# Last expert tiles shared by two experts' halves of 128 rows: 136 tiles in place of 144

## The edit

Experts' rows are counted in halves of 128. All tiles but the last eight are of one expert as before; an expert's last rows take a tile of their own only if there are more than 128 of them. If there are 1 to 128, they are an odd half. The last eight tiles hold two halves each, each half with an expert of its own, so up to 16 odd halves find a place. `TILES` is then 136. The last eight tiles (mixed tiles) have two loads of 128 rows on SP, twelve pairs of matmuls of 128 columns in `up` and twelve pairs with the weights of either expert in `down`, eight Gelus of 128 columns, and two small operations in the head on DVE. PE, ACT and DVE run 15 turns in their loops (PE) and have the last 16 tiles unrolled, eight plain and eight mixed; in the plain ones the experts come from the packed words, in the mixed ones from a word for two tiles (`halves_of`). The halves' first rows, experts and words are computed by DVE between `turn_experts` and the credits of the buffers.

```diff
-TILES = (TOKENS * K + E * (SLOTS - 1)) // SLOTS + 1
...
+TILES = (TOKENS * K // P + E) // 2
...
+            def loaded(eng, h, q):
+
+                mixed = isinstance(h, int) and h >= FIRST_HALF
+                eng.wait_ge(rows_in[q], FIRST_HALF * 16 + (h - FIRST_HALF + 1) * 32 if mixed else h * 16 + 16)
...
+            def halves_of(eng, k):
+
+                four = eng.value_load(half_words[0:1, k // 2:k // 2 + 1], min_val=0, max_val=E ** 4 - 1)
+                return [[eng.snap(four // E ** (2 * j + s) % E, min_val=0, max_val=E - 1) for s in range(2)] for j in range(2)]
...
+                    sp.wait_ge(halves_set, 1)
+                    for k in range(TURN):
+                        n, h, q = tile(LAST, k)
+                        sp.wait_ge(turned.sem, turned.free(n, GROUP))
+                        sp.wait_ge(match_ready.sem, match_ready.free(n, GROUP))
+                        for i in range(2):
+                            at = sp.value_load(half_row[0:1, 2 * k + i:2 * k + i + 1], min_val=0, max_val=E * REGION + P)
+                            sp.dma_start(rows2[q][:, i, :], dispatch[bass.ds(at, P), :]).then_inc(rows_in[q], 16)
...
+                        slots = (slice(0, SLOTS),) if len(e) == 1 else (slice(0, P), slice(P, SLOTS))
                         for part in range(2):
                             act.wait_ge(up_psum.sem, up_psum.done(n, part))
                             act.wait_ge(h_ready.sem, h_ready.free(n, 2, part))
                             apart(act)
                             for cc in range(2 * part, 2 * part + 2):
-                                ins = act.activation(act_h[u][:, cc, :], psU[u][:, cc, :], ACT.Gelu,
-                                                     bias=b1T[:, bass.ds(e * FC + cc, 1)], scale=unscale[:, 0:1])
+                                for i, at in enumerate(slots):
+                                    ins = act.activation(act_h[u][:, cc, at], psU[u][:, cc, at], ACT.Gelu,
+                                                         bias=b1T[:, bass.ds(e[i] * FC + cc, 1)], scale=unscale[:, 0:1])
                             ins.then_inc(gelu_ready.sem, 1)
...
+                        elif k + 2 < 2 * TURN:
+                            if k == TURN - 2:
+                                act.wait_ge(halves_set, 1)
+                            if k % 2 == 0:
+                                pair = halves_of(act, k + 2 - TURN)
+                            gelu(*tile(LAST, k + 2 - TURN), pair[k % 2])
+                        weigh_y(*tile(LAST - 1 + k // TURN, k % TURN))
...
-                        hi, lo = xT16[u][:, 0, :], xT16[u][:, 1, :]
+                        slots = (slice(0, SLOTS),) if len(e) == 1 else (slice(0, P), slice(P, SLOTS))
                         for cc in range(FC):
                             if cc % 2 == 0:
                                 pe.wait_ge(gelu_ready.sem, gelu_ready.free(n, 2, cc // 2))
-                            wh = weights_of(W1S, 0, e, cc)
-                            wl = weights_of(W1S, 1, e, cc)
-                            pe.matmul(psU[u][:, cc, :], wh, hi, start=True, stop=False)
-                            pe.matmul(psU[u][:, cc, :], wh, lo, start=False, stop=False)
-                            ins = pe.matmul(psU[u][:, cc, :], wl, hi, start=False, stop=True)
+                            for i, at in enumerate(slots):
+                                hi, lo = xT16[u][:, 0, at], xT16[u][:, 1, at]
+                                wh = weights_of(W1S, 0, e[i], cc)
+                                wl = weights_of(W1S, 1, e[i], cc)
+                                pe.matmul(psU[u][:, cc, at], wh, hi, start=True, stop=False)
+                                pe.matmul(psU[u][:, cc, at], wh, lo, start=False, stop=False)
+                                ins = pe.matmul(psU[u][:, cc, at], wl, hi, start=False, stop=True)
                             if cc % 2:
...
-                            wh = weights_of(W2S, 0, e, cc)
-                            wl = weights_of(W2S, 1, e, cc)
+                            wh = [weights_of(W2S, 0, e[s % len(e)], cc) for s in range(2)]
+                            wl = [weights_of(W2S, 1, e[s % len(e)], cc) for s in range(2)]
                             rows_of = [slice(s * P, (s + 1) * P) for s in range(2)]
                             for s in range(2):
-                                pe.matmul(psY[s][:, 0:D], h_hi[u][:, cc, rows_of[s]], wh, start=(cc == 0), stop=False)
+                                pe.matmul(psY[s][:, 0:D], h_hi[u][:, cc, rows_of[s]], wh[s], start=(cc == 0), stop=False)
                             for s in range(2):
-                                pe.matmul(psY[s][:, 0:D], h_hi[u][:, cc, rows_of[s]], wl, start=False, stop=False)
+                                pe.matmul(psY[s][:, 0:D], h_hi[u][:, cc, rows_of[s]], wl[s], start=False, stop=False)
                             for s in range(2):
-                                ins = pe.matmul(psY[s][:, 0:D], h_lo[u][:, cc, rows_of[s]], wh, start=False, stop=(cc == FC - 1))
+                                ins = pe.matmul(psY[s][:, 0:D], h_lo[u][:, cc, rows_of[s]], wh[s], start=False, stop=(cc == FC - 1))
...
+                    pe.wait_ge(halves_set, 1)
+                    for k in range(2 * TURN):
+                        if k < TURN and k % GROUP == 0:
+                            e = experts(pe, (LAST - 1) * (TURN // GROUP) + k // GROUP)
+                        if k + 3 < 2 * TURN:
+                            turn(*tile(LAST - 1 + (k + 3) // TURN, (k + 3) % TURN))
+                        if k >= TURN and k % 2 == 0:
+                            pair = later
                         if k + 2 < TURN:
-                            up(*tile(LAST, k + 2), one_expert(pe, LAST * TURN + k + 2))
-                        down(*tile(LAST, k), one_expert(pe, LAST * TURN + k))
+                            up(*tile(LAST - 1, k + 2), [e[k % GROUP + 2]])
+                        elif k + 2 < 2 * TURN:
+                            if k % 2 == 0:
+                                later = halves_of(pe, k + 2 - TURN)
+                            up(*tile(LAST, k + 2 - TURN), later[k % 2])
+                        if k < TURN:
+                            down(*tile(LAST - 1, k), [e[k % GROUP]])
+                        else:
+                            down(*tile(LAST, k - TURN), pair[k % 2])
...
-                    v.tensor_scalar(fill_i[:, STAGES - 1, :], base[:, NB, :], float(SLOTS - 1), None, ALU.add).then_inc(c.sem, c.step())
+                    v.tensor_scalar(fill_i[:, STAGES - 1, :], base[:, NB, :], float(P - 1), None, ALU.add).then_inc(c.sem, c.step())
...
-                    v.tensor_scalar(all_groups[:], end_at[0:1, SPANS - 1:], float(GROUP - 1), None, ALU.add).then_inc(c.sem, c.step())
-                    v.wait_ge(c.sem, c.now())
-                    v.tensor_single_scalar(all_groups[:], all_groups[:], 2, ALU.logical_shift_right).then_inc(groups_set, 1)
+
+                    v.tensor_scalar(odd_i[:], base[:, NB, :], float(P - 1), None, ALU.add).then_inc(c.sem, c.step())
+                    v.tensor_scalar(past_full[:], end_at[:, SPANS - 1:], -float(LAST * TURN), 0.0, ALU.add, ALU.max).then_inc(c.sem, c.step())
+                    v.wait_ge(c.sem, c.now())
+                    v.tensor_single_scalar(odd_i[:], odd_i[:], 7, ALU.logical_shift_right).then_inc(c.sem, c.step())
+                    v.tensor_scalar(past_full[:], past_full[:], 2.0, None, ALU.mult).then_inc(c.sem, c.step())
+                    v.wait_ge(c.sem, c.now())
+                    v.tensor_copy(odd_at[:], odd_i[:]).then_inc(c.sem, c.step())
+                    v.wait_ge(c.sem, c.now())
+                    v.scalar_tensor_tensor(odd[:], fill[:, STAGES, :], -2.0, odd_at[:], ALU.mult, ALU.add).then_inc(c.sem, c.step())
+                    v.tensor_scalar(odd_jump[:, 0, :], fill[:, STAGES, :], float(SLOTS), -float(E * REGION), ALU.mult, ALU.add).then_inc(c.sem, c.step())
+                    v.tensor_scalar(odd_jump[:, 1, :], iota_e[:], -float(E - 1), None, ALU.add).then_inc(c.sem, c.step())
+                    v.wait_ge(c.sem, c.now())
+                    v.tensor_tensor_scan(odd_at[:], one_at[:, 0:E], odd[:], 0.0, ALU.mult, ALU.add).then_inc(c.sem, c.step())
+                    v.tensor_tensor(odd_jump[:], odd_jump[:], odd[:].unsqueeze(1).to_broadcast([P, 2, E]), ALU.mult).then_inc(c.sem, c.step())
+                    v.wait_ge(c.sem, c.now())
+                    v.tensor_scalar(odd_at[:], odd_at[:], past_full[:, 0:1], None, ALU.add).then_inc(c.sem, c.step())
+                    v.wait_ge(c.sem, c.now())
+                    v.tensor_tensor(half_is, half_n[:, 0, :].unsqueeze(2).to_broadcast([P, 2 * TURN, E]),
+                                    odd_at[:].unsqueeze(1).to_broadcast([P, 2 * TURN, E]), ALU.is_equal).then_inc(c.sem, c.step())
+                    v.wait_ge(c.sem, c.now())
+                    for a in range(2):
```

(33 more changed lines are left out.)

81 lines of the change are left out of this document (51 added, 30 removed).

## The program it belongs to

```python
x = x + layernorm(attn(layernorm(x)))                       # 16 x 512 x 128, float32
logits = -dist2(x_n, keys) + x_n @ rw.T + rb                # x_n = layernorm(x)
topv, topi = top_k(logits, 4); w = softmax(topv)
hidden = gelu(x_n @ w1[e].T + b1[e])                        # 128 -> 512, for each chosen expert e
exp_out = hidden @ w2[e].T + b2[e]                          # 512 -> 128
x = x + layernorm(sum over the 4 chosen of w * exp_out)
```

## Baseline

| | us |
|---|---|
| median of 3 runs (lowest to highest) | 880.84 (880.16 to 884.67) |
| the profiled execution | 880.86 |
| its span | 879.1 |
| PE busy in the span | 739.8 (84%) |
| DVE busy | 730.2 (83%) |
| ACT busy | 602.3 (69%) |
| POOL busy | 594.7 (68%) |
| POOL's `dispatch` DMAs, 256 | 254.2, mean 0.99 |
| POOL's `expert_out` DMAs, 288 | 300.2, mean 1.04 |

### One profiled run, no edit

One profiled execution on the slowest core, in us unless ns is written; L12 is line 12 of the kernel. 1 busy time (PEld: TensorE's weight loads), 2 busy tenths in 40 slices (PEclk: granted clock), 3 DMA queues, 4 the chain that ended last, 5 costly groups with the idle time before them and its releaser, 6 DMA issues.

```text
span 879.1 us, 27064 instructions
## 1 busy us (share of the span) xinstructions
PE 739.8 (84%) x6997; PEld 573.1 (65%) x6998; DVE 730.2 (83%) x2515; ACT 602.3 (69%) x1507; POOL 594.7 (68%) x593
## 2 busy tenths in 40 slices
PE   4788888888888644999999999999999999988950
PEld 2555455545554432888888888888888898875420
DVE  5468898888888864989898999998999999985994
ACT  5655565555645431988988898888889898882252
POOL 2005777777777777777777777777777766664762
PEclk9678998899889755999999999999999999999985
DMA  9901111111111113443333323333333322257932
GB/s 274 310 3 41 58 58 58 62 57 58 59 58 62 55 57 101 141 144 123 99 97 95 98 95 96 99 96 95 99 96 96 100 89 77 73 175 264 384 95 72
DMA packets 92379, 93.83 MB, mean 107 GB/s; under 512 B 13074, under 2 KB 72059, under 8 KB 92329
## 3 DMA queue, kind: packets, MB, share of 16 engines
q1 hardware_dynamic: 74080, 57.31, 22.1%
q0 software_dynamic: 17568, 35.77, 11.1%
q10 hardware_dynamic: 680, 0.22, 0.1%
HBM read 50.87 MB, written 44.45 MB: 108 GB/s over the span
## 4 chain that ended last, share of the span: by engine, by line
PE 50%; DVE 22%; issue 11%; ACT 9%; POOL 3%; DMA 3%; ACTq 1%; DVEq 0%; SPq 0%; POOLq 0%
PE bank L943 6%; PE psU L1062 6%; PE psU L1064 5%; PE psU L1063 5%; PE bank L1078 5%; PE bank L1080 5%; PE bank L1082 5%; PE bank L1046 3%; POOL expert_out L581 3%; PE bank L968 2%; DMA expert_out<-xproj,back 2%; DVE outs L1251 2%; ACT outs L725 2%; DVE hT L1492 2%; ACT xT L819 2%
## 5 line engine op out<-in xcount | busy, mean ns | idle before, releaser
L581 POOL DMA_INDIRECT expert_out<-xproj,back x288 | 300.2, 1042 | 103.4 <-issue 79.4
L573 POOL DMA_INDIRECT dispatch<-rows_all,place x256 | 254.2, 993 | 99.3 <-issue 76.8
L1078 PE MATMUL bank<-W2S,hT 128*128 x1152 | 158.6, 219 | 4.9 <-issue 2.1
L1062 PE MATMUL psU<-xT,W1S 128*128 128x256 f16 x576 | 158.5, 275 | 4.1 <-issue 1.2
L1080 PE MATMUL bank<-W2S,hT 128*128 x1152 | 158.8, 219 | 0.0
L1082 PE MATMUL bank<-W2S,wctx 128*128 x1152 | 158.3, 219 | 0.0
L1063 PE MATMUL psU<-xT,W1S 128*128 128x256 f16 x576 | 157.8, 274 | 0.0
L1064 PE MATMUL psU<-xT,W1S 128*128 128x256 f16 x576 | 157.7, 274 | 0.0
L819 ACT ACTIVATE xn<-psU,b1T,unscale 128x256 f32<-128x256 f32 x288 | 139.7, 564 | 25.4 <-DVE wctx L1494 10.4
L819 ACT ACTIVATE xT<-psU,b1T,unscale 128x256 f32<-128x256 f32 x288 | 139.6, 564 | 16.8 <-issue 7.5
L1494 DVE SCALAR_TENSOR_TENSOR wctx<-xn,scales,hT 128x512 f16<-128x512 f32 x144 | 108.3, 752 | 5.1
(11 more groups left out here) (283 smaller groups left out, 1344.2 us busy)
## 6 DMA issues: line engine op xcount, KB each, us to landing
rows<-dispatch SPq DMA_DIRECT2D x144, 144.0 KB
W1S<-expert_out SPq DMA_DIRECT2D x6, 1024.0 KB, 13.0
expert_out<-xproj,back POOLq DMA_INDIRECT x288
W1S<-in_L_ffn_w_dram SPq DMA_DIRECT2D x8, 512.0 KB, 7.6
W2S<-in_L_ffn_w_dram SPq DMA_DIRECT2D x8, 512.0 KB, 8.7
dispatch<-rows_all,place POOLq DMA_INDIRECT x256, 2.3
W2S<-expert_out SPq DMA_DIRECT2D x4, 1024.0 KB, 14.6
out_dram<-X SPq DMA_DIRECT2D x16, 256.0 KB, 2.3
```

What stands on the lines that cost most here:

```text
L573: pool.indirect_dma_start(dispatch[:, :], bass.IndirectOffsetOnAxis(ap=place[u][:, j * K + k:j * K + k + 1], axis=0), rows[u][:, j, :], No ...
L581: pool.indirect_dma_start(expert_out[:, :], bass.IndirectOffsetOnAxis(ap=back[q][:, s:s + 1], axis=0), y[q][:, s, :], None, bounds_check=l ...
L1062: pe.matmul(psU[u][:, cc, :], wh, hi, start=True, stop=False)
L1078: pe.matmul(psY[s][:, 0:D], h_hi[u][:, cc, rows_of[s]], wh, start=(cc == 0), stop=False)
```

## On the chip

Faster: a run takes 1.6% less time than it did.

The changed kernel takes **867.69 us** (median of 4 runs, 864.11 to 871.28) against 880.78 of the kernel before (4 runs, 880.16 to 884.67): ratio **0.9839**, 95% interval 0.9808 to 0.987, taken over all runs of both (the two medians alone give 0.985). So it is faster by some 1.6%, clear of noise. Its profiled execution took 868.11 us, its span is 866.1 us. The forecast was 867.3. That the total fits does not make each term right, so the same points of the trace are read again.

What follows compares the result with a forecast made beforehand. PE was taken to set the loop's pace at 3.06 us a tile, with POOL's fixed order costing some 5.8 us in the first two thirds. Terms -24.5 + 8.2 + 2.6 + 0.2 = -13.5 us gave 867.3 us, range 857 to 875.

Steps and rivals of the forecast that it cites:

- A turn less, -24.5: Expert loop: 136 tiles run instead of 144, so one whole turn of eight tiles goes, -24.5 us.
- The last two turns, +8.2: Last sixteen tiles, eight plain and eight mixed: 59.8 us for 51.6, +8.2 us, mixed tiles 4.67 us on PE.
- The price of 0.125 us an address: PE's sequencer in mixed tiles: each new weight address from a register costs 0.125 us, 32 a tile, 4.0 us.
- sixteen addresses make a stage 2.0 us: Mixed `up` or `down` on PE: sixteen new addresses take 2.0 us and don't hide under 1.33 us of matmuls.
- Tables, +5.4 at the first tile: DVE's new table operations ahead of the credits delay the first load of rows and first tile by 5.4 us.
- POOL gives back 2.8 of it, +2.6 net: POOL starts results late anyway, so the tables' 5.4 us delay nets +2.6 us, bounds 2.4 and 5.4.
- the 5 that I had named as proof against the step: Sign at tile 96: coming later by over 5 us would prove the step wrong; only 2.6 was expected.
- The end, +0.2: Final block sums: early blocks arrive in time, +0.2 us for the longer stream behind, bound +1.5.
- The rival of free addresses: Mixed tiles: PE's queue hides the addresses, ACT binds at 3.3 us a tile, total 858.1 us; chance 0.18.
- The clock: Mixed turn: clock stays 1.00; the rival has it drop to 1.2 GHz, total 888 us, chance 0.04.

Runs made afterwards that it cites:

- experiments 4 and 5: Changed kernel, mixed tiles: PE's weights fixed 861.44 us, ACT's biases too 857.95; four Gelus of 256 with PE's addresses fixed 854.83, from registers 866.37.
- experiment 6: Changed kernel with `down` of the mixed tiles taking two fixed experts' weights, `up` keeping addresses from registers: 862.09 us.
- experiment 7: Changed kernel with PE reading the four packed words in the first four plain unrolled steps: 866.2 us alone, 862.95 with credits also ahead of the halves' tables.
- experiment 2: Changed kernel with the buffers' credits raised ahead of the halves' tables: 862.76 and 862.55 us in two runs, ratios 0.9809 and 0.9778.
- experiment 3: Changed kernel with 26 further dependent small DVE steps between the halves' tables and the credits: 875.97 us.

## Looking back

### Why the forecast came out right, and where its terms did not

- **A turn less, -24.5**: measured -24.46.
- **The last two turns, +8.2**: measured +8.19. By groups: six plain steps 17.6 us (18.0 forecast), two with a mixed `up` alone 8.0 (7.8), six with both 28.3 (28.0), two with `down` alone 5.9 (6.0). The price of 0.125 us an address shows in the rows (0.12), and experiments 4 and 5 show that PE's register work, not ACT, the waits or the array, is the bound. But that sixteen addresses make a stage 2.0 us is too simple: experiment 6 has such a stage in 1.34. It holds where the tiles want 32, and the sequencer is the bound. Inside the six steps two terms miss and cancel. Steps without a word are 4.34 to 4.52 (4.47 by my terms), and a word costs 0.7 us (experiment 7), not 0.4, which is 0.9 more for three. The first of the six, behind a plain tile, is 0.7 cheaper than the others. That the group comes to 28.3 is in part luck, and single steps lie between 4.34 and 5.27, not all between 4.5 and 4.8 as forecast.
- **Tables, +5.4 at the first tile**: 5.1 to 5.3.
- **POOL gives back 2.8 of it, +2.6 net**: the pair of profiles says only 1.0 given back and 4.8 net (4.1 from the packing on), short of the 5 that I had named as proof against the step, and well off the forecast. The 4.8 are the packing, 0.7 later, POOL's first result, 2.9 later behind it, and 1.1 more from there to tile 96. The last has no term in the forecast, and its cause was not tried; the eight profiles with this place of the tables have 297.0 to 297.7 us for that stretch, the two of before 296.1 and 296.2. The second profile of before and experiment 2 put the net at 2.7 to 2.9. The mechanism, a lead that is used up, is shown by POOL's 3.38 us of idle time and by experiment 3. The size rests on the lead, which I read off one profile as 3.0 us; it was 2.2 there and 4.4 in the other. One profile of each kernel could not have told it.
- **The end, +0.2**: wrong in sign; -1.5 was measured. The blocks were as forecast, with no wait. 1.3 us lies behind the start of the last add, in the closing of the program; twelve profiles of the changed kernel's kind agree, and two of before. I had no term for it, and its cause was not tried.
- **The rival of free addresses**: its mechanism did not act, and its size was wrong too. A Gelu of 128 was taken as 0.25 us and takes 0.34, so ACT's floor is 3.50, not 3.2 to 3.3.
- **The clock**: 1.00 throughout the mixed turn, at 16.19 us busy of 17.50.

The two misses nearly cancel in this pair of profiles, and that the total is within 0.4 us is luck to that extent: the end is 1.7 us under its term, tile 96 is 2.2 over, of which 0.7 is that the routing happened to end later in the profile after.

### What to carry to other kernels

Splitting a tile in two keeps the array's work but doubles what is paid for each instruction: here the addresses from registers on PE's sequencer (32 in a tile at 0.12 us) and the fixed part of an ACT instruction. Count the sequencer as an engine of its own, with its own sum for each tile and not for each stage. New scalar work belongs behind the credits that start the next stage, when nothing of that stage reads it. And before a term of 2 us is judged from two profiles, take a second profile of the same kernel, and measure from the nearest common event.

### What the runs showed of the hardware, unexpected

- A Gelu of 128 columns takes 0.34 us (eight in 2.74), one of 256 0.48 (four in 1.93): half the columns save less than a third.
- A dependent small step on DVE costs 0.26 us with its wait (26 in 6.7).
- Sixteen weight addresses from registers in one stage of 24 matmuls cost nothing where PE's sequencer had got ahead (1.34 us), and 0.67 us where it had not (2.01).
- One packed word read and decoded on PE in the mixed turn costs 0.7 us (2.8 for four); under plain steps the same four cost 1.9.
- A wait of 1.98 us of PE was followed by a clock of 0.50, while mixed tiles with gaps of some 0.1 to 0.6 us kept it at 1.00.
- The start of POOL's first scatter varies from 68.0 to 75.7 us between fourteen profiles and carries what follows with it; why was not tried.
